# Encoder layers as seven products of half-size blocks

## The diff under test

The rows (two halves of 512), the inner dimension (two halves of 1024) and the output columns (two halves of 1024) of every encoder layer, and of the top layer's part, are each cut in two. Of the resulting 2 x 2 blocks, seven products of sums or differences of blocks are taken in place of eight products of blocks (a Winograd form), and each product is added to or subtracted from the blocks of the output that contain it. A product has two column groups (`LEFT`, `RIGHT`) of four steps, and a step is 24 matmuls, as a chunk was; the top layer's share (`TOPS`) is two steps per product. The sums of weights are taken by VectorE, the sums of left factors (`x` or `h`) by GpSimd, out of blocks that are loaded anew for each product. For a product that two blocks of the output need, VectorE or ScalarE reads its bank once for each. The loop over halves is gone: all rows of an encoder's layer are worked on before the next layer, the normalisation of one half of the rows lies beside later products, and the transposes stand ahead of the fourth step in eight groups per encoder. The gathers of `strength` on GpSimd stand behind its last sum in place of at the start. `y_stored` is allocated one level further out.

The diff, cut to its core:

```diff
+PRODUCTS = (
+    dict(a=((0, 0), None, 0), b=((0, 1), (1, 1), -1), starts=(((0, 1), 1), ((1, 1), 1)), adds=(), completes=None),
+    dict(a=((0, 0), (0, 1), 1), b=((1, 1), None, 0), starts=(((0, 0), -1),), adds=(((0, 1), 1),), completes=(0, 1)),
+    dict(a=((0, 0), (1, 1), 1), b=((0, 0), (1, 1), 1), starts=(), adds=(((0, 0), 1), ((1, 1), 1)), completes=None),
+    dict(a=((0, 1), (1, 1), -1), b=((1, 0), (1, 1), 1), starts=(), adds=(((0, 0), 1),), completes=None),
+    dict(a=((1, 1), None, 0), b=((1, 0), (0, 0), -1), starts=(((1, 0), 1),), adds=(((0, 0), 1),), completes=(0, 0)),
+    dict(a=((1, 0), (1, 1), 1), b=((0, 0), None, 0), starts=(), adds=(((1, 0), 1), ((1, 1), -1)), completes=(1, 0)),
+    dict(a=((1, 0), (0, 0), -1), b=((0, 0), (0, 1), 1), starts=(), adds=(((1, 1), 1),), completes=(1, 1)),
+)
+LEFT, TOPS, RIGHT = 0, 1, 2
...
+    RING, XRING, ARING = 3, 3, CH + 1
...
+    groups = [(E, L, p, kind) for E in range(ENC) for L in range(2) for p in range(NP)
+              for kind in (LEFT, TOPS, RIGHT) if kind != TOPS or (E == 0 and L == 0)]
+    group_at = {g: G for G, g in enumerate(groups)}
+    steps = [(G, c) for G, g in enumerate(groups) for c in range(CH // 2 if g[3] == TOPS else CH)]
...
+    def a_job(s):
+        G, c = steps[s]
+        E, L, p, kind = groups[G]
+        if kind == LEFT and c < 2:
+            return a_of(E, L, p, 2 + c)
+        if kind == RIGHT and c in (1, 3):
+            a = a_of(E, L, p, CH) + c // 2
+            return a if a < NA else None
+        return None
...
+    TURN = {(0, 5, RIGHT): (0, 0), (0, 6, LEFT): (0, 4), (0, 6, RIGHT): (0, 8), (1, 0, LEFT): (0, 12),
+            (1, 0, RIGHT): (1, 8), (1, 1, LEFT): (1, 12), (1, 1, RIGHT): (1, 0), (1, 2, LEFT): (1, 4)}
...
+            def load_w(s):
+                G, c = steps[s]
+                E, L, p, kind = groups[G]
+                first, second, _ = PRODUCTS[p]["b"]
+                for n, blk in ((1, second), (0, first)):
+                    if blk is None:
+                        continue
+                    if s >= RING and n and product_of(s - RING)["b"][1] is not None:
+                        sp.wait_ge(w_summed, sums_to[s - RING])
+                    elif s >= RING:
+                        sp.wait_ge(w_low_done, s - RING + 1)
+                    kh, nh = blk
+                    if kind == TOPS:
+                        src = w_top1x[nh, kh * CH // 2 + c]
+                    else:
+                        src = w_enc[E, 4 * L + 2 * nh + kind // 2, kh * CH + c]
+                    sp.dma_start(raw[:, s % RING, n], src).then_inc(raw_ld[s % RING], 16)
+            def load_x(a):
+                E, L, p, c = a_product(a)
+                if L == 1:
+                    return
+                first, second, _ = PRODUCTS[p]["a"]
+                if E and p == 0 and c == 0:
+                    sp.wait_ge(low_stored[2], 32 * E)
+                    sp.wait_ge(low_stored[0], 64 * E)
+                if a >= XRING:
+                    sp.wait_ge(a_low_done, a - XRING + 1)
+                for n, blk in ((1, second), (0, first)):
+                    if blk is not None:
+                        sp.dma_start(x_slot(a, n), x_st[blk[0], blk[1] * CH + c]).then_inc(x_ld[a % XRING], 16)
...
+            def sum_of_a(a):
+                E, L, p, c = a_product(a)
+                first, second, sign = PRODUCTS[p]["a"]
+                if second is None:
+                    return
+                op = ALU.add if sign > 0 else ALU.subtract
+                if L == 0:
+                    pool.wait_ge(x_ld[a % XRING], x_loads_to[a])
+                    nc.gpsimd.tensor_tensor(x_slot(a), x_slot(a), x_slot(a, 1), op).then_inc(a_summed, 1)
+                    return
+                pool.wait_ge(a_low_done, a)
+                for kb in range(KB):
+                    j = c * KB + kb
+                    for blk in (first, second):
+                        pool.wait_ge(gelu_done, turns_to(E, blk[0], blk[1] * (KT // 2) + j))
+                    ins = nc.gpsimd.tensor_tensor(by_tile(a_temp[:, kb]), h_cols(first, c, kb), h_cols(second, c, kb), op)
+                ins.then_inc(a_summed, 1)
+            for s in range(len(steps)):
+                if a_job(s) is not None:
+                    sum_of_a(a_job(s))
...
+            def high_of_w(s):
+                if product_of(s)["b"][1] is None:
+                    act.wait_ge(raw_ld[s % RING], w_loads_to[s])
+                else:
+                    act.wait_ge(w_summed, sums_to[s])
+                if s >= RING:
+                    act.wait_ge(used, s - RING + 1)
+                nc.scalar.copy(w_high[:, s % RING], raw[:, s % RING, 0]).then_inc(w_high_done, 1)
...
+            def high_of_a(a):
+                E, L, p, c = a_product(a)
+                first, second, _ = PRODUCTS[p]["a"]
+                if a >= ARING:
+                    act.wait_ge(used, last_use(a - ARING))
+                if second is not None:
+                    act.wait_ge(a_summed, a_sums_to[a])
+                elif L == 0:
+                    act.wait_ge(x_ld[a % XRING], x_loads_to[a])
+                if L == 0:
+                    nc.scalar.copy(a_high[:, a % ARING], x_slot(a)).then_inc(a_high_done, 1)
+                elif second is not None:
+                    nc.scalar.copy(a_high[:, a % ARING], a_temp[:]).then_inc(a_high_done, 1)
+                else:
+                    for kb in range(KB):
+                        act.wait_ge(gelu_done, turns_to(E, first[0], first[1] * (KT // 2) + c * KB + kb))
+                        ins = nc.scalar.copy(by_tile(a_high[:, a % ARING, kb]), h_cols(first, c, kb))
+                    ins.then_inc(a_high_done, 1)
...
+                for blk, sign in starts:
+                    for m in range(2 * part, 2 * part + 2):
+                        if kind == TOPS:
+                            out, bias = top_blk[blk][:, m], bias_t1[:, 2 * blk[1] + m:2 * blk[1] + m + 1]
+                        else:
+                            n = kind // 2
+                            col = (2 * blk[1] + n) * 4 + m
+                            out, bias = part_of(blk, n)[:, m], bias2[:, E, col:col + 1]
+                        ins = nc.scalar.activation(out, banks[:, G % 2, m], ACT.Identity, bias=bias, scale=float(sign))
+                ins.then_inc(act_out, 1)
...
+            def normalise(E, half, side):
+                act.wait_ge(ln_steps, ln_step(E, half, 5))
+                for t in range(half * BT, (half + 1) * BT):
+                    cols = slice(side * D // 2, (side + 1) * D // 2)
+                    nc.scalar.activation(h_rows[:, t, cols], h_rows[:, t, cols], ACT.Identity, bias=shift[:, t:t + 1],
+                                         scale=std[:, t:t + 1]).then_inc(ln_done, 1)
...
+            def sum_of_w(s):
+                _, second, sign = product_of(s)["b"]
+                if second is None:
+                    return
+                dve.wait_ge(raw_ld[s % RING], w_loads_to[s])
+                nc.vector.tensor_tensor(raw[:, s % RING, 0], raw[:, s % RING, 0], raw[:, s % RING, 1],
+                                        ALU.add if sign > 0 else ALU.subtract).then_inc(w_summed, 1)
+            def low_of_w(s):
+                dve.wait_ge(w_high_done, s + 1)
+                nc.vector.tensor_tensor(w_low[:, s % RING], raw[:, s % RING, 0], w_high[:, s % RING].bitcast(F32),
+                                        ALU.subtract).then_inc(w_low_done, 1)
+            def low_of_a(a):
+                E, L, p, c = a_product(a)
+                first, second, _ = PRODUCTS[p]["a"]
+                dve.wait_ge(a_high_done, a + 1)
+                high = a_high[:, a % ARING].bitcast(F32)
+                if L == 0:
+                    nc.vector.tensor_tensor(a_low[:, a % ARING], x_slot(a), high, ALU.subtract
+                                            ).then_inc(a_low_done, 1)
+                elif second is not None:
+                    nc.vector.tensor_tensor(a_low[:, a % ARING], a_temp[:], high, ALU.subtract).then_inc(a_low_done, 1)
+                else:
+                    for kb in range(KB):
+                        ins = nc.vector.tensor_tensor(by_tile(a_low[:, a % ARING, kb]), h_cols(first, c, kb),
+                                                      by_tile(a_high[:, a % ARING, kb].bitcast(F32)), ALU.subtract)
+                    ins.then_inc(a_low_done, 1)
...
+                for t in range(2 * part, 2 * part + 2):
+                    bank = banks[:, G % 2, t]
+                    if not columns:
+                        for blk, sign in product["starts"]:
+                            cols = slice((2 * blk[1] + n) * N512, (2 * blk[1] + n + 1) * N512)
+                            if sign > 0:
+                                ins = nc.vector.tensor_tensor(rows_of(blk, n, t), bank, b1_rows[:, cols], ALU.add)
+                            else:
```

(269 more changed lines are left out.)

403 lines of the change are left out of this document (122 added, 281 removed).

## What the kernel has to compute

```python
def enc(W1, b1, g, be, W2, b2):
    h = gelu(_ln(x @ W1.T + b1, g, be), approximate=False)
    return (h @ W2.T + b2).reshape(Bsz, N, D)
sr = enc(er_W1, er_b1, er_g1, er_be1, er_W2, er_b2)
si = enc(ei_W1, ei_b1, ei_g1, ei_be1, ei_W2, ei_b2)
...
h = jnp.concatenate([z, r_x], axis=1)
h = jnp.maximum(h @ W_top1 + b_top1, 0.0)
```

## Baseline

| | before |
|---|---|
| time, median of 3 runs (us) | 3020.34 (3018.96 to 3021.06) |
| profiled execution's own time (us) | 3020.98 |
| span of the profile (us) | 3018.9 |
| TensorE matmuls, busy (us, share) | 2760.7 (91%) |
| VectorE, busy | 1732.0 (57%) |
| ScalarE, busy | 1277.2 (42%) |
| GpSimd, busy | 508.5 (17%) |
| transfers, mean (GB/s) | 140 |

### One profiled run, no edit

One profiled execution on the slowest core, in us unless ns is written; L12 is line 12 of the kernel. 1 busy time (PEld: TensorE's weight loads), 2 busy tenths in 40 slices (PEclk: granted clock), 3 DMA queues, 4 the chain that ended last, 5 costly groups with the idle time before them and its releaser, 6 DMA issues. The chain is left out here.

```text
span 3018.9 us, 34071 instructions
## 1 busy us (share of the span) xinstructions
PE 2760.7 (91%) x13272; PEld 2318.3 (77%) x13272; DVE 1732.0 (57%) x1674; ACT 1277.2 (42%) x2185; POOL 508.5 (17%) x259
## 2 busy tenths in 40 slices
PE   8999999999799999999978999999899978991668
PEld 6878888888688788887867888888778867781666
DVE  3343232432333422325224799999986789978855
ACT  2132221322212322113212677777874467645631
POOL 5000000000000000000002477677743200000000
PEclk9999999999899999999998999999999989995789
DMA  5323433234433244233425556555456645654200
GB/s 184 98 91 133 153 126 98 98 126 153 148 104 98 98 154 153 97 98 99 154 100 168 165 174 185 155 157 146 147 209 232 242 153 197 245 204 134 77 32 0
DMA packets 257144, 421.74 MB, mean 140 GB/s; under 512 B 12170, under 2 KB 188474, under 8 KB 245587
## 3 DMA queue, kind: packets, MB, share of 16 engines
q1 hardware_dynamic: 218082, 339.10, 34.9%
q10 hardware_dynamic: 37712, 80.23, 7.4%
q0 software_dynamic: 1184, 0.18, 0.1%
HBM read 320.90 MB, written 104.86 MB: 141 GB/s over the span
## 5 line engine op out<-in xcount | busy, mean ns | idle before, releaser
L271 DVE TENSOR_TENSOR enc_w_low<-enc_raw,enc_w_high 128x1024 fp32r<-128x1024 f32 x272 | 332.9, 1224 | 956.6 <-ACT enc_w_high L179 956.6
L179 ACT CAST enc_w_high<-enc_raw 128x1024 fp32r<-128x1024 f32 x272 | 286.9, 1055 | 1122.4 <-PE enc_banks L24 1122.2
L22 PE MATMUL enc_banks<-enc_w_high,enc_x_high 128*128 128x512 f32 x1024 | 400.8, 391 | 27.9 <-DVE enc_w_low L271 27.9
L22 PE MATMUL enc_banks<-enc_h_high,enc_w_high 128*128 128x512 f32 x1024 | 400.5, 391 | 8.8 <-DVE enc_h_low L343 8.8
L23 PE MATMUL enc_banks<-enc_w_low,enc_x_high 128*128 128x512 f32 x1024 | 400.5, 391 | 0.0
L24 PE MATMUL enc_banks<-enc_w_high,enc_x_low 128*128 128x512 f32 x1024 | 400.1, 391 | 0.0
L23 PE MATMUL enc_banks<-enc_h_low,enc_w_high 128*128 128x512 f32 x1024 | 400.0, 391 | 0.0
L24 PE MATMUL enc_banks<-enc_h_high,enc_w_low 128*128 128x512 f32 x1024 | 399.8, 390 | 0.0
L979 ACT ACTIVATE att_pv<-att_v,att_wts 128x128 f32<-128x128 f32 x976 | 292.8, 398 | 0.7 <-POOL att_wv_low L1357 0.7
L1357 POOL TENSOR_TENSOR att_wv_low<-att_w_raw,att_wv_high 128x256 fp32r<-128x256 f32 x16 | 18.2, 1155 | 1545.1 <-ACT att_wv_high L928 1545.1
L22 PEld LDWEIGHTS enc_banks<-enc_w_high,enc_x_high 128*128 128x128 f32 x1024 | 193.5, 189 | 68.8 <-DVE enc_w_low L271 28.4
(11 more groups left out here) (260 smaller groups left out, 5206.7 us busy)
## 6 DMA issues: line engine op xcount, KB each, us to landing
enc_raw<-w_enc SPq DMA_DIRECT2D x256, 512.0 KB, 3.5
rows<-s_scratch SPq DMA_DIRECT2D x64, 1024.0 KB, 6.0
s_scratch<-enc_h_rows ACTq DMA_DIRECT2D x32, 1024.0 KB, 4.9
o_scratch<-att_pv ACTq DMA_DIRECT2D x64, 256.0 KB, 4.0
rows<-o_scratch SPq DMA_DIRECT2D x16, 1024.0 KB, 5.9
pos_z<-z_scratch SPq DMA_DIRECT2D x16, 1024.0 KB, 6.3
enc_raw<-x_st SPq DMA_DIRECT2D x16, 512.0 KB, 4.4
enc_raw<-w_top1x SPq DMA_DIRECT2D x16, 512.0 KB, 3.4
```

What stands on the lines that cost most here:

```text
L22: pe.matmul(out, w_high, x_high, start=first, stop=False)
L179: nc.scalar.copy(w_high[:, ring], raw[:, slot(n)]).then_inc(high_done, 1)
L271: nc.vector.tensor_tensor(w_low[:, ring], raw[:, slot(n)], w_high[:, ring].bitcast(F32), ALU.subtract).then_inc(low_done, 1)
```

## Timing with the edit

The kernel now needs 7.2% less time.

| | before | after |
|---|---|---|
| time, median (us) | 3019.65 (3017.05 to 3021.06) | 2801.04 (2799.11 to 2802.43) |
| span of the profile (us) | 3018.9 | 2800.5 |

The ratio is 0.9277, with a 95% interval from 0.926 to 0.9293: 218.6 us less. Both kernels ran on the same chip, four runs each.

The account below looks back on a forecast made before the run. TensorE was taken to set the pace through both encoders, a matmul starting every 0.227 us. From 3020 us, 185 for matmuls and some 30 for waits came off (2805), 13 were added: 2818 us, 8 times in 10 between 2790 and 2865.

Parts of the forecast that it names:

- Fewer matmuls, 185 us: Encoder layers and top layer's part: seven products instead of eight, 816 fewer matmuls at 0.227 us, 185 us all on the path.
- Waits returned, 30 us: Both halves at once, normalisation spread over later products: most of 19.4 us idle (420 to 800 us) returns, some 30 us altogether.
- Engines with room: Added sums fit: VectorE some 4.4 us per 5.4 us step of the dearest product, GpSimd 2.5 us every second; no slowing.
- 13 us for transfers and handovers: Loads rise to 289 GB/s in the dearest product, room to some 330; 13 us added for waits there and at handovers.
- The way to the other side: Sum, rounding, difference and slower transfers hold 238 steps to 7 us: encoders about 1,670, kernel near 3,110 us; slower overall 0.04.

## Review

### Why the prediction was right, and where its terms were off

2818 us were forecast, between 2790 and 2865, and 2801.04 came.

- **Fewer matmuls, 185 us: right, and the main cause of the outcome.** The forecast took 816 matmuls at the 0.227 us between their starts. With 816 matmuls put back and all else left as it is, the kernel took 2986.5 us, 185.5 us more than the 2801.04 of the change. The start-to-start distance is the price of a matmul in a full stream; its duration of 0.39 us overlaps with the next and would have given 318 us.
- **Waits returned, 30 us: right in kind, too small.** The encoders gave 46.4 us beside the matmuls, as the kernel with the 816 put back shows: its encoders end at 1522.6 us and those of before at 1569.0, with equal counts. Of this 31.4 us were idle time, near the forecast; 15.70 us of that stood at the turn from one half of the rows to the other, which the forecast took for a normalisation. The other 15 us were time in which TensorE was busy but slower: 1526.1 us before for 6,784 matmuls and transposes, 1511.4 with the 816 put back for as many. The forecast left it out. Some 7 us of it are the clock: before, 36 matmuls ran at a granted clock of 0.50, around the waits, and took 15.0 us instead of 8.2; after, the clock was 1.00 in the mean of the encoders. Most of the rest lies at the 256 transposes, busy for 35.97 us before and 30.55 with the change.
- **Engines with room: right, though one reading failed.** The forecast said that VectorE would not be slowed by GpSimd, because its 3072-column products in the attention take 1.20 ns a column beside a busy GpSimd, as much as in the encoder. Yet the difference of weights, by which VectorE makes their low part, rose from 1224 to 1419 ns. With GpSimd's sums cut to 8 columns of a tile it took 1227 ns under the same traffic, so those sums are the cause. The row was misread: 3688 ns is a mean over products that met GpSimd and products that didn't. VectorE's order of time in the kernel before, in the attention:

```profile
2001.47 4.00 DVE L1458 TENSOR_TENSOR att_prod<-att_qk 128x3072 f32<-128x3072 f32 x1
...
2013.60 3.36 DVE L1458 TENSOR_TENSOR att_prod<-att_qk 128x3072 f32<-128x3072 f32 x1
```

  And GpSimd's around the first of the two:

```profile
1999.85 2.41 POOL L1382 TENSOR_TENSOR att_pv<-att_pv 128x1024 f32<-128x1024 f32 x1
2002.34 4.29 POOL L1386 TENSOR_TENSOR att_pv<-att_pv 128x512 f32<-128x512 f32 x1
...
2009.78 1.33 POOL L1386 TENSOR_TENSOR att_pv<-att_pv 128x512 f32<-128x512 f32 x1
```

  Alone the product takes 3.36 us. The other one began 0.79 us before GpSimd's first sum ended, at 2002.26, and took 4.00. GpSimd's next sum began inside that product, ended 1.16 us behind it and took 4.29 us; a sum of the same shape that met only short instructions of VectorE took 1.33. In both cases, as in the 3.03 us difference of the kernel after, the instruction that began later ended a little less than its undisturbed time behind the end of the earlier one. Undisturbed, the 3072 columns cost 1.09 ns each and the 1024 of the encoder 1.20 (1224 ns), so a slowed mean of 1.20 looked like no slowing. The Trainium skill, in "SBUF — State Buffer", section "Who interferes with whom", says that a VectorE instruction with two inputs in SBUF contends with a GpSimd instruction that reads SBUF. By that rule the 2.40 us sum of the kernel after holds up a difference, and the trace agrees (3.03 us in place of 1.22), and so do the adds with an operand in PSUM, which stay at 0.68 us. The miss cost no time inside the encoders: with the sums nearly left out they ended at 1338.1 us, against 1337.7, and VectorE still has 294.5 us of waits for ScalarE before its differences of weights.
- **13 us for transfers and handovers: the sum about right, by luck.** The transfers were forecast at 289 GB/s in the dearest product; 304 GB/s were moved between 700 and 840 us, at a share of 0.82, and TensorE was busy 140.00 of 140 us. They cost nothing. The handover to the attention cost 10.0 us, a wait of 35.05 us instead of 25.05. Its main cause is the 32 gathers of the strength, which the change set behind GpSimd's last sum and the forecast did not name: set first again, they bring the wait to 26.5 us and the kernel to 2791.41 us.
- **The way to the other side**, a step of 7 us set by the chain of sum, rounding and difference, did not come near: TensorE had no wait in the encoders beyond the 11.2 us at the start. Its price was put at 3,110 us; 1,670 us of encoders in place of the 1569 before give some 3,120.

So the forecast was 17 us too high: 16 us too little for what comes back beside the matmuls and 3 us too much for the waits, less 3 us that the code behind the handover took longer, for a cause that stays open.

### What to carry to other kernels

The seven products, as the table `PRODUCTS` of the diff lists them, are Strassen's, not the sums of Winograd's form. Where TensorE runs without a gap, price a cut of its work at the distance between starts and then ask of each feeding engine only whether it makes TensorE wait; here a VectorE busy 955 us of the encoders' 1338, where it had been busy 558 of 1569, did not. Before work is moved from VectorE to GpSimd, look in the order of time, not in the means, whether the two slow each other: moving the left sums onto GpSimd, 252 us of its time, saved VectorE 23 us and the kernel nothing that could be measured (2793.56 us with the sums on VectorE, 2791.41 with them on GpSimd, gathers first in both). And work that is nearly free beside something else, as 32 gathers at the start (one new wait of 1.6 us), can cost more at a handover where the other engines wait for the last one: there the same gathers held TensorE for 8.6 us.

### What was not expected of the hardware

VectorE's 1024-column difference of two SBUF operands took up to 3.42 us where it met a sum on GpSimd, with a median of 1.23 us over all 238, while a 512-column add with one operand in PSUM took 0.68 us in both cases. The Trainium skill, in "Perfetto Trace Analysis", section "Optimizing Scalar/DVE Operations", warns that offloading between these two engines might not help; here it returned 23 us of VectorE's time for 252 us of GpSimd's. TensorE's granted clock was 1.00 in the mean from the start to 1338 us, beside transfers of up to 334 GB/s in the first 40 us.
